# A macaron layer on one core: ScalarE writes the first pass's normalised rows, and the order of places, logits and exponentials changes in both fronts

## What was changed

The rows of the first pass are written by ScalarE (`normalise_pair`, scale and bias) after VectorE's `shifts`; in the first front ScalarE's list has them between its other pieces. In the second front VectorE works out the first half's places ahead of the fourth pair's rows, the third pair's remainders come behind those rows, TensorE forms the second half's logits between the two halves of gate_up(1, 1), ScalarE's exponentials come before shared_silu(1, 1) with a table load on either side, and route_tiles comes earlier in the second pass. WARM and the fillers of the hand-over are fewer.

```diff
@@ -27,7 +27,7 @@
 BLOCKS = SH_BLOCKS + RT_BLOCKS
 HALF = 512
 STEPS = 2 * SH_BLOCKS
-WARM = 22
+WARM = 20
 GU = 4 * P
 WB = GU + H
 SCALE = 2.5
@@ -598,8 +598,6 @@
             pool.wait_ge(s_rh, 1)
             pool.tensor_tensor(rw[:, :, 1, :], wsm[:, C_RW:C_END].rearrange("p (c e) -> p c e", c=HC),
                                rw[:, :, 0, :].bitcast(F32), ALU.subtract).then_inc(s_rl, 1)
-
-            pool.wait_ge(s_xn, 2)
             shared_low(0)
             scatter_half(0, 0)
             ffn(0)
@@ -678,8 +676,8 @@
                 act.wait_ge(s_ln, 2 * n + 1)
                 act.activation(rs[:, ts], lnv[:, ts], ACT.Exp, scale=-0.5).then_inc(s_ln, 1)
 
-            def normalise_pair(b):
-                act.wait_ge(s_shift, b + 1)
+            def normalise_pair(p, b):
+                act.wait_ge(s_shift, PAIRS * p + b + 1)
                 for t in (2 * b, 2 * b + 1):
                     i = act.activation(xa[:, t, 0:H], x[:, t, :], ACT.Identity, scale=rs[:, t:t + 1], bias=nm[:, t:t + 1])
                 i.then_inc(s_xn, 1)
@@ -807,14 +805,18 @@
 
             act.preload_act_table_set("natural_log_exp_and_others")
             inv_std(0, half_tiles(0))
-            shared_high(0)
             act.wait_ge(s_router, 16)
             act.activation(rw[:, :, 0, :], wsm[:, C_RW:C_END].rearrange("p (c e) -> p c e", c=HC), ACT.Copy).then_inc(s_rh, 1)
+            normalise_pair(0, 0)
+            normalise_pair(0, 1)
             highs(0, 0)
+            shared_high(0)
             shared_high(1)
             inv_std(1, half_tiles(1))
+            normalise_pair(0, 2)
+            route_exp(0, 0)
+            normalise_pair(0, 3)
             shared_high(2)
-            route_exp(0, 0)
             highs(0, 1)
             act.preload_act_table_set("silu_and_others")
             shared_silu(0, 0)
@@ -851,16 +853,16 @@
 
             mid_inv_std(0)
             mid_inv_std(1)
-            normalise_pair(0)
-            normalise_pair(1)
+            normalise_pair(1, 0)
+            normalise_pair(1, 1)
             highs(1, 0)
             mid_inv_std(2)
             keys_high(0)
             queries_high(0)
-            normalise_pair(2)
+            normalise_pair(1, 2)
             mid_inv_std(3)
             queries_high(1)
-            normalise_pair(3)
+            normalise_pair(1, 3)
             highs(1, 1, slice(0, 1))
             queries_high(2)
             highs(1, 1, slice(1, 2))
@@ -946,9 +948,10 @@
             shared_silu(1, 0)
             highs_pair(3)
             shared_hidden(1, 0)
-            shared_silu(1, 1)
             act.preload_act_table_set("natural_log_exp_and_others")
             route_exp(1, 1)
+            act.preload_act_table_set("silu_and_others")
+            shared_silu(1, 1)
             ffn(1)
 
 
@@ -1103,7 +1106,7 @@
                 gate_up(f, 5)
                 down(f, 0)
                 down(f, 1)
-                keep_clock(12, bank[6])
+                keep_clock(4 + 4 * f, bank[6])
                 pe.wait_ge(s_row, f + 1)
                 pe.wait_ge(s_tab, f + 1)
                 expert = load_numbers(mybir.EngineType.PE, tabi, NS, E - 1, "a count of experts, cut off at the last one")
@@ -1320,8 +1323,9 @@
             turn_pair(3)
             pe.wait_ge(s_att, TT)
             pe.wait_ge(s_pal, UNITS)
-            gate_up(1, 1)
+            gate_up(1, 1, slice(0, 1))
             logits(1, 1)
+            gate_up(1, 1, slice(1, 2))
             ffn(1)
 
 
@@ -1372,8 +1376,10 @@
                     if t % 2:
                         i.then_inc(s_xn, 1)
 
-            def norm_half(p, h):
-                norm(2 * p + h, half_tiles(h), lambda t: xa[:, t, 0:H])
+            def shifts(ts, pairs):
+
+                dve.scalar_tensor_tensor(out=nm[:, ts], in0=mv[:, ts, 0], scalar=-1.0, in1=rs[:, ts],
+                                         op0=ALU.mult, op1=ALU.mult).then_inc(s_shift, pairs)
 
             def bn_pair(b):
                 dve.wait_ge(s_x2, 2 * b + 2)
@@ -1583,12 +1589,15 @@
                 else:
                     shared_hidden(f, 2)
                 route_slots(f, 1)
+                if f:
+                    route_tiles(f)
                 shared_low(f, 1)
                 if f == 0:
                     shared_hidden(f, 2)
                 shared_hidden(f, 3)
                 shared_low(f, 2)
-                route_tiles(f)
+                if f == 0:
+                    route_tiles(f)
                 shared_low(f, 3)
                 shared_hidden(f, 4)
                 shared_hidden(f, 5)
@@ -1620,17 +1629,17 @@
             dve.wait_ge(s_x[1], 16)
             bn(pair_tiles(1))
             variance(half_tiles(0))
+            inverses(0, half_tiles(0))
+            shifts(half_tiles(0), 2)
             dve.wait_ge(s_x[2], 16)
             stats(pair_tiles(2))
-            norm_half(0, 0)
             bn(pair_tiles(3))
+            variance(half_tiles(1))
             lows(0, 0)
-            variance(half_tiles(1))
+            inverses(1, half_tiles(1))
+            shifts(half_tiles(1), 2)
             block_low(1)
-            inverses(1, half_tiles(1))
-            rows(pair_tiles(2))
             route_scores(0, 0)
-            rows(pair_tiles(3))
             route_probs(0, 0)
             route_groups(0, 0)
             route_experts(0, 0)
@@ -1653,11 +1662,8 @@
                 variance(pair_tiles(b))
 
             def mid_shift(b):
-
-                ts = pair_tiles(b)
-                inverses(2 + b, ts)
-                dve.scalar_tensor_tensor(out=nm[:, ts], in0=mv[:, ts, 0], scalar=-1.0, in1=rs[:, ts],
-                                         op0=ALU.mult, op1=ALU.mult).then_inc(s_shift, 1)
+                inverses(2 + b, pair_tiles(b))
+                shifts(pair_tiles(b), 1)
 
             combine(0, 0)
             mid_bn(0)
@@ -1793,14 +1799,14 @@
             route_experts(1, 0)
             add_heads(TT - 1, bank[3])
             bn_pair(3)
+            route_slots(1, 0)
+            norm_pair(3)
             lows_pair(2)
-            norm_pair(3)
-            route_slots(1, 0)
             lows_pair(3)
             shared_hidden(1, 0)
             shared_low(1, 0)
+            route_scores(1, 1)
             shared_hidden(1, 1)
-            route_scores(1, 1)
             route_probs(1, 1)
             route_groups(1, 1)
             ffn(1)
```

## What the kernel has to compute

```python
x = x + 0.5 * ffn(layernorm(x))      # shared MLP + 8 routed experts, top 2 of 8 within 2 of 4 groups
x = x + attention(layernorm(x))      # window of 128, 16 heads, 4 key/value groups
x = x + 0.5 * ffn(layernorm(x))      # the same FFN weights again

logits = x @ router.T; scores = sigmoid(logits); sfc = scores + bias
# two best groups (sum of their 2 experts), two best experts in them, weights normalised, times 2.5
out = sum_e cw[:, e] * (silu(x @ gate_e.T) * (x @ up_e.T)) @ down_e.T  +  shared_mlp(x)
```

## The kernel as it stood

| | before |
|---|---|
| median of 3 runs (lowest to highest) | 340.91 us (340.26 to 342.75) |
| profiled execution: its own time, its span | 341.15 us, 339.4 us |
| PE busy | 299.4 us, 88% |
| DVE busy | 265.6 us, 78% |
| ACT busy | 205.8 us, 61% |
| POOL busy | 176.1 us, 52% |
| 16 scatters of rows a pass (L566), 32 in all | 33.6 us, 1049 ns each |
| the two fronts | about 0 to 51 us and 227 to 272 us |

### Profiler output for the unedited kernel

One profiled execution on the slowest core, in us unless ns is written; L12 is line 12 of the kernel. 1 busy time (PEld: TensorE's weight loads), 2 busy tenths in 40 slices (PEclk: granted clock), 3 DMA queues, 4 the chain that ended last, 5 costly groups with the idle time before them and its releaser, 6 DMA issues.

```text
span 339.4 us, 6957 instructions
## 1 busy us (share of the span) xinstructions
PE 299.4 (88%) x1880; PEld 249.2 (73%) x1880; DVE 265.6 (78%) x736; ACT 205.8 (61%) x626; POOL 176.1 (52%) x251
## 2 busy tenths in 40 slices
PE   8998998999999899799999988778999999999800
PEld 3776967899984488697777876667889789899700
DVE  4988897866767985979889889989888877666636
ACT  2565944477651467979899878674557355666500
POOL 7247732576772057746556545533177326767710
PEclk9989999999999999969999999999999999999955
DMA  6989656244315203444322322920023623432246
GB/s 216 266 206 276 209 144 207 68 128 111 82 70 178 90 13 83 101 96 94 70 65 63 74 60 43 280 58 2 9 102 135 185 84 90 126 97 79 79 153 232
DMA packets 50741, 40.06 MB, mean 118 GB/s; under 512 B 14091, under 2 KB 45583, under 8 KB 50576
## 3 DMA queue, kind: packets, MB, share of 16 engines
q1 hardware_dynamic: 46960, 31.16, 33.8%
q0 software_dynamic: 3744, 8.47, 7.1%
HBM read 21.54 MB, written 13.60 MB: 104 GB/s over the span
## 4 chain that ended last, share of the span: by engine, by line
DVE 23%; PE 22%; POOL 15%; ACT 14%; issue 12%; DMA 11%; SPq 0%; POOLq 0%; DVEq 0%; ACTq 0%
PE psum L985 14%; POOL y_dram L584 9%; ACT prob L888 8%; DMA y_dram<-y,yi 4%; POOL xg_dram L566 3%; POOL yi L578 3%; DVE x L1573 3%; DVE psum L1681 3%; DVE nmax L1684 2%; DMA xg<-xg_dram 2%; DMA yab<-y_dram 2%; ACT pall L907 2%; DVE xa L1371 1%; DMA x<-x_in 1%; DVE bst L1343 1%
## 5 line engine op out<-in xcount | busy, mean ns | idle before, releaser
L584 POOL DMA_INDIRECT y_dram<-y,yi x46 | 48.6, 1058 | 37.3 <-ACT y L757 17.9
L649 POOL TENSOR_SCALAR_AFFINE_SELECT pcur<-pall 128x512 fp32r<-128x512 f32 x64 | 41.3, 649 | 40.3 <-ACT pall L907 29.7
L888 ACT ACTIVATE prob<-psum,nmax 128x128 f32<-128x128 f32 x128 | 45.6, 381 | 8.5 <-DVE nmax L1684 8.2
L566 POOL DMA_INDIRECT xg_dram<-xa,idx x32 | 33.6, 1049 | 30.5 <-DVE idx L1474 21.4
L1088 PE MATMUL psum<-dnw,uh 128*128 x184 | 38.8, 303 | 0.7 <-DVE uh L1567 0.7
L985 PE MATMUL psum<-guh,th 128*128 x92 | 33.6, 366 | 2.9 <-DVE tl L1550 2.8
L1095 PE MATMUL psum<-zeros 128*128 128x512 bf16 x140 | 34.5, 400 | 1.5 <-POOL zeros L520 1.5
L743 ACT ACTIVATE sg<-psum 128x176 f32<-128x176 f32 x46 | 14.6, 318 | 28.7 <-PE psum L985 28.7
L985 PE MATMUL psum<-guh,tl 128*128 x92 | 29.8, 324 | 0.0
L985 PE MATMUL psum<-gul,th 128*128 x92 | 29.6, 322 | 0.0
L1088 PEld LDWEIGHTS psum<-dnw,uh 128*128 128x128 f32 x184 | 28.1, 189 | 1.7 <-issue 1.5
(11 more groups left out here) (260 smaller groups left out, 916.3 us busy)
## 6 DMA issues: line engine op xcount, KB each, us to landing
xg<-xg_dram SPq DMA_DIRECT2D x46, 130.0 KB, 2.3
graw<-w_blocks SPq DMA_DIRECT2D x22, 256.0 KB, 5.3
yab<-y_dram SPq DMA_DIRECT2D x8, 512.0 KB, 5.1
qring<-qs SPq DMA_DIRECT2D x64, 64.0 KB, 2.1
xg_dram<-padrow SPq DMA_DIRECT2D x17, 130.0 KB, 3.0
wsm<-w_small SPq DMA_DIRECT2D x1, 1216.0 KB, 6.9
sraw<-w_blocks SPq DMA_DIRECT2D x3, 384.0 KB, 5.8
out_dram<-x SPq DMA_DIRECT2D x4, 256.0 KB, 2.2
```

The costliest lines, as they stand in the source:

```text
L566: pool.indirect_dma_start(xg_dram, bass.IndirectOffsetOnAxis(ap=idx[:, a, t:t + 1].bitcast(U32), axis=0), xa[:, t, :], None, bounds_check= ...
L584: pool.indirect_dma_start(y_dram, bass.IndirectOffsetOnAxis(ap=yi[:, s:s + 1].bitcast(U32), axis=0), y[:, s % YR, :], None, bounds_check=T ...
L649: pool.affine_select(out=pcur[:, s, w, :].rearrange("p (h q) -> p h q", h=QG), in_=pall[:, s, w, :].rearrange("p (h q) -> p h q", h=QG), c ...
L888: i = act.activation(prob[:, s, h * P:(h + 1) * P], bank[2 * s + h // 2][:, lo:lo + P], ACT.Exp, bias=nmax[:, s, h:h + 1], accum_out=psums ...
```

## Expected

The prediction took the relay between engines, in the second front the time when the second half's places are known, as the bound: +3.2 - 0.5 = +2.7 us, taken as 2.0 for overlapping hand-offs, so 342.9 us, range 339.6 to 346.0.

## Timing with the edit

The edit cost 1.7% of the run time.

| | before | after |
|---|---|---|
| median | 340.59 us (339.99 to 342.75, 4 runs) | 346.45 us (345.42 to 347.44, 4 runs) |
| ratio to before | | 1.017, 95% interval 1.013 to 1.021 |
| profiled execution: its own time, its span | 341.15 us, 339.4 us | 345.42 us, 343.7 us |
| PE busy | 299.4 us | 294.2 us |

The change made the kernel 1.7% slower, just past the upper end of the range. TensorE's busy time fell by 5.2 us, 4.9 of it fillers (34.5 to 29.6 us), while the span grew by 4.3 us: TensorE stood longer.

The account below looks back on a forecast made before the run.

Parts of the forecast that it names:

- The direction: Whole kernel: slower by 2.0 us, to 342.9 us; chances faster 0.09, within 1% 0.67, slower 0.24.
- The first front gains 0.5 us: First front: ScalarE writes the first half's rows about 0.9 us earlier; 0.5 us is left where TensorE awaits second logits.
- The relay of exponentials, table load, silu and product: Second front: table load 1.28, silu 0.58 and product 0.68 us now lie between exponentials and probabilities, 2.6 us with hand-offs.
- the exponentials come 0.6 us later: Second front: the second half's exponentials start at about 248.6 instead of 247.98 us, as TensorE's longer stand eats earlier logits.
- The fourth pair's transpose: Second front: it waits for the third pair's remainders, moved behind the places, so TensorE stands about 1.3 us longer.
- The 0.7 us that the forecast took off its sum: Whole kernel: the terms summed to +2.7 us, but 2.0 was taken, as some hand-offs may overlap.
- The mask, places, scatters and gathered rows follow by 3.2 us: Second front, second half: the delay of the exponentials and the steps behind them passes on to the gathered rows, +3.2 us.
- 1.28 us a tile: Middle of each front: GpSimd's scatters take about 1.28 us a tile and carry the relay to the routed blocks.
- the 342.9 forecast: Whole kernel: the forecast time in us, 2.0 us slower than before, range 339.6 to 346.0.
- Fillers hide under the waits: Hand-overs: eight fillers instead of 12 hide under the second front's delay; four instead of 12 remove nothing at the first.

## Review

### Why the prediction had the direction and not the cause

The kernel became 1.7% slower (340.59 to 346.45 us). The main cause is one line of the change: in the second pass VectorE works out the table of blocks, 3.5 us of small operations, ahead of the remainder and the product that free the banks, TensorE's result memory, for the last gate and up product of the shared MLP. TensorE stood 2.81 us for it, and the matmuls behind ran at 1.2 GHz for a while (0.63 us each instead of 0.39). With the table alone put back the ratio to before fell from 1.017 to 1.0047; with the table alone moved in the kernel before, it rose to 1.0105. The rest, about 0.6% by the middles of intervals that overlap and so less firmly shown, goes with the first half's places ahead of the fourth pair's rows together with the logits between the halves of a shared product: with the table and the exponentials put back the ratio was 1.0055, and with these two put back as well 0.9995.

Point by point:

- **The direction.** The prediction had slower by 2.0 us, range 339.6 to 346.0, with a chance of 0.67 for within 1%; the time was 346.45 us, 1.7% up. The direction was right and the size missed, and since the loss came in the main from a part of the change that the sum did not contain, the direction was in part luck.
- **The first front gains 0.5 us: it gained nothing.** The first half's rows did come earlier (7.11 against 8.20 us), but the second logits did not: 21.60 to 21.94 us in the six traces with the new first front, 21.23 and 21.73 us in the two with the old one. With all orders of the second front put back the ratio was 0.9995, in an interval (0.9948 to 1.0042) that could hide 0.5 us, so it is the traces that speak against the gain. ScalarE needs 0.52 us a tile where VectorE needs 0.34, and its list puts the second half's rows behind other work.
- **The relay of exponentials, table load, silu and product puts 2.6 us ahead of the probabilities, and the exponentials come 0.6 us later: the steps were there, near the forecast sizes.** From the first mask to the exponentials 9.73 us after, 9.25 before; from there to the second mask 6.18 us after and 3.71 before. Together 2.95 us, 3.2 forecast. The fourth pair's transpose waited 1.28 us longer, 1.3 forecast. The 0.7 us that the forecast took off its sum for hand-offs that may overlap had no row to show it, then or now.
- **The failed step: "The mask, places, scatters and gathered rows follow by 3.2 us", with the places of the second half as what sets the start of the routed blocks, and the early table at nothing.** In the kernel after they did not set it. Counted from the first mask, the gather was issued at 30.97 us against 29.85 before, 1.1 us later, while TensorE reached the end of the shared product 7.8 us later (273.49 - 236.66 = 36.83 against 267.78 - 238.73 = 29.05). The path changed from the gather to TensorE, because the early table was left out of the reckoning altogether: it was in the diff, and only the queue behind it had to be read. In the kernel before, the product that TensorE waited for ended at 255.89 us and its piece of the shared product began at 256.37: 0.48 us to spare, less a hand-off of 0.14, against a table of 3.5 us (254.59 to 258.06 us after).
- **Why 3.2 us were only 1.1 at the gather.** In the kernel before, the second half's places were not yet the limit, though they were ready only about 0.1 us in time: the 16 scatters ran without a break behind the first half's places, at 1.28 us for each scatter, and there are two scatters to a tile, where the prediction had 1.28 us a tile. From the first mask the ninth scatter started 2.75 us later after (18.60 against 15.85) and the last 1.98 us (27.72 against 25.74), and the gather was issued sooner behind it, 3.25 against 4.11 us. The three traces with the early table have 3.25 to 3.60 us there, the five with the late one 4.11 to 5.39 us. With the table late again the second half's places did set the start: the gather was issued 3.5 us later than before from the first mask, and with the exponentials late as well 2.2 us later, and TensorE waited 1.54 and 0.89 us for it (one execution each, the first the longest of its ten). By the ratio the kernel with the late table took 342.2 us, near the 342.9 forecast; but this is a kernel without the part that cost most.
- **The price of the exponentials' order was an error of attribution too.** With the exponentials alone put behind the silu again, the ratio was 1.0134 against 1.017, intervals overlapping; put back where the table was late already, it changed nothing that can be measured (1.0055 against 1.0047). The old order only works with the old place of the logits: with the logits between the halves, the product with the silu waits 1.61 us for the second half.
- **Fillers hide under the waits: borne out as far as the runs go.** With all orders of the second front as before, eight fillers instead of twelve left TensorE 1.46 us without work at the second hand-over (0.23 before), and four instead of twelve left it 1.86 us at the first; neither was followed by slow matmuls, and that kernel was level with the one before (ratio 0.9995). The fillers were not changed by themselves.

Whether the lower clock itself adds its 1.7 us to the time stays open. Each of the eight traces shows at least one stretch at the lower clock before 270 us. In the three kernels with the early table one stands right behind the wait of 2.8 or 2.9 us, in the five others none does; but two of the three, the kernel after and the one with the table alone moved, have no other before 270 us, where all the rest have one between 140 and 240 us. With the table alone moved, TensorE ended the shared product 5.95 us later in the trace, counted from the first mask (35.00 against 29.05), about 3 us more than its wait of 2.90 us; the time rose by 3.6 us, in an interval of 1.9 to 5.2 us that does not separate the wait from the wait and the clock.

VectorE worked its list in order, so an item that nobody waited for yet delayed one that TensorE waited for: the table ended at 258.06 us, the remainder behind it at 258.65, and the freeing product, behind the silu that needed the remainder done, ran at 259.38 us. The Trainium skill, "PSUM — Partial Sum Buffer", section "Engine vs sequencer instructions", states that "ScalarE/VectorE/GpSimdE queues are strict FIFO", first in, first out, and the trace agrees.

### What to carry to other kernels

When a piece of work is moved ahead in an engine's list, look at every item that it now precedes, and for each at who waits for it and how much it had to spare: here 3.5 us of work went ahead of a product with 0.48 us to spare, and cost 1.2% of the kernel. What the earlier piece brings is worth something only if its own chain ends last: with the table alone moved, the gather was issued 1.46 us earlier from the first mask (28.39 against 29.85), but TensorE, made later by the same move, no longer waited for it. Orders that three engines share are to be judged together: putting the exponentials back alone moved the ratio by 0.4% (within the intervals), and by nothing that can be measured once the table was back.

### What the runs showed of the hardware

- The lower TensorE clock is not tied to one place of a kernel. The kernel before had it from 20 to 28 and from 140 to 152 us; with the exponentials put back it came at 24, at 220 and, behind the wait, at 263 us; with both, the table and the exponentials, put back at 220. All eight have it again near their end, from 320 us or later. Two waits of about 1 us within the attention were followed by it in the kernel before (141.14 and 143.51 us, granted clock 0.50 from 144 to 148 us) and not in the kernel after (140.59 and 142.96 us, clock 1.00). The Trainium skill, "TensorE: Matmul & The Clock Gate", section "What's actually happening", states that the clock follows how busy the engine has been recently; the waits of 2.8 and 2.9 us agree, each with slow matmuls behind it, while the pairs of 1 us did not decide it.
- A table load of ScalarE took 1.28 us, and the next activation followed at once: loaded from 246.64 us, the silu started at 247.93. The Trainium skill, "ScalarE: Activation LUTs", section "What ACT_TABLE_LOAD costs", gives 1283 ns for the load, which agrees, and 1380 ns of drain beside it, which did not appear here: the load started 0.02 us after the activation ahead of it had ended (246.39 + 0.23). The measurement decides here: a switch cost 1.28 us.
- The 16 scatters of rows in the second front started about 1.28 us apart when nothing held them up (0.97 us busy and 0.30 us between), and in the kernel before the gather was issued 4.11 us after the last had started.
